# Loading x and layer 0's weights inside the first attention's loop, and merged weights in the last attention

### What is the reference?

```
for b in range(32):                     # layer 0: no Wo, scale 1/16; layer 3: out = (p @ v) @ Wo.T + bo, scale 1/4
    xn = (x[b] - mean(x[b])) / sqrt(var(x[b]) + 1e-5)
    q, k, v = xn @ Wq + bq, ctx[b] @ Wk + bk, ctx[b] @ Wv + bv
    p = softmax(q @ k.T * scale)
    x[b] = x[b] + tanh(gate) * (p @ v)  # layer 3: tanh(gate) * out
# layer 0's feed-forward uses w_gate, w_up, w_down rounded to 4 bits, one scale for each block of 32
```

### Which lines change?

`phase_start` and `phase_ln(k, "ln0")` are gone. Their work is done inside `phase_one_head_attention`: x is loaded in groups of 8 chunks, one for each of the first sequences, statistics and norms are made some sequences ahead, and the feed-forward weights are loaded, rounded and turned at sequences 3 to 24. The reciprocal root is a power on GpSimd. GpSimd also splits the normalised x into f16 halves ahead of the turn; TensorE turns both halves by matmuls with an f16 identity, and ScalarE copies both out. The attention of layer 3 is rewritten on the plan of the first one: Wq and Wk merged, Wv and Wo merged, all products in three f16 terms.

```diff
-                phase_start(k, (a["L0_wg"], a["L0_wu"], a["L0_wd"]))
-                phase_ln(k, "ln0")
                 phase_one_head_attention(k, "att0", 0, ..., 1.0 / 16, (a["L0_wg"], a["L0_wu"], a["L0_wd"]), wT)
+    TURN, CUT, EVERY = 9, 1, 6
+        XG, LEAD = 8, 2
# sync: weights, gates first, then in the loop
+                    if b < 2:
+                        load_x(b)
...
+                    if b >= 2 and b < k.NC // XG:
+                        load_x(b)
+                    if b in (2, 6, 10):
+                        sp.dma_start(w4[b // 4], q4[b // 4]).then_inc(w4_loaded[b // 4], 16)
# tensor
                 def turn_x(n):
-                    pe.wait_ge(xln_ready, (n + 1) * SC)
-                    wait(pe, xT_ready, n)
-                    turn(ps_xT, xln).then_inc(x_turned, 1)
+                    pe.wait_ge(x_split, n + 1)
+                    wait(pe, xT_ready, 2 * n)
+                    for part, out in enumerate((ps_xT, ps_m)):
+                        for h in range(DH):
+                            for c in range(SC):
+                                mm = nc.tensor.matmul(out[...], xp[part][...], eye[:, :], ...)
+                    mm.then_inc(x_turned, 1)
# scalar
+                def x_out(n):          # was: x_high on ScalarE, x_low on DVE
+                    act.wait_ge(x_turned, n + 1)
+                    wait(act, scored, n - 1)
+                    for part, ps in enumerate((ps_xT, ps_m)):
+                        a.activation(xTp[n % 2][part][:, :], ps[:, :], ACT.Copy).then_inc(xT_ready, 1)
# gpsimd
+                def split_x(n):
+                    pool.wait_ge(xln_ready, (n + 1) * SC)
+                    wait(pool, x_turned, n)
+                    pool.tensor_tensor(xp[0][:, :], xln[:, :], zero[:, :], ALU.add).then_inc(xh_ready, 1)
+                    pool.wait_ge(xh_ready, n + 1)
+                    pool.tensor_tensor(xp[1][:, :], xln[:, :], xp[0][:, :], ALU.subtract).then_inc(x_split, 1)
+                def root(g):
+                    pool.wait_ge(ln_step, 8 * (g + 1) - 1)
+                    pool.tensor_tensor(k.rstd[:, g * XG:(g + 1) * XG], m2[:, :], fixed[-0.5][:, :], ALU.pow).then_inc(ln_root, 1)
                 for n in range(NB):
                     ...                # the two operations that split the context
+                    if n == 0:
+                        root(0)
+                        split_x(0)
+                    if (n + LEAD) * SC % XG == 0 and (n + LEAD) * SC < k.NC:
+                        root((n + LEAD) * SC // XG)
+                    if on(n + 1):
+                        split_x(n + 1)
                     ...                # add_bias(n - 1)
+                    i, at = divmod(n - CUT - 2, EVERY)
+                    if 0 <= i < 3 and at == 2:
+                        w4_divide(i)
+                    if 0 <= i < 3 and at == 5:
+                        w4_multiply(i)
# vector, ahead of the loop: input_statistics for 4 sequences, norms(0), shifts(0); in the loop
+                    for ahead in ((2 * n + 4, 2 * n + 5) if n < 3 else (n + 7,)):
+                        if on(ahead):
+                            input_statistics(ahead)
...
+                    if at == 3 and g < k.NC // XG:
+                        norms(g)
+                    i, at = divmod(n - CUT - 2, EVERY)
+                    if 0 <= i < 3 and at == 0:
+                        w4_scales(i)
+                    if 0 <= i < 3 and at == 3:
+                        w4_round(i)
# phase_attention_with_output, ahead of its loop (the loop is then that of the first attention, without store and w4)
+                pe.wait_ge(w_loaded, NW)
+                # ps_m = Wk Wq and the two bias products, as in the first attention
+                for m in range(DH):
+                    for h in range(DH):
+                        mm = nc.tensor.matmul(ps_v[:, m * D:(m + 1) * D], Wv[...], Wo[:, h * D:(h + 1) * D], start=h == 0, stop=h == DH - 1)
+                mm.then_inc(merged, 1)
```

More of the change, by code:

```diff
@@ L77 @@
     pass
[L81 to L157, removed]
@@ L223, in turning @@
         def turning(n):
-            return divmod(n - 2, GROUPS) if 2 <= n < 2 + 3 * GROUPS else None
+            i, g = divmod(n - TURN, EVERY)
+            return (i, g) if 0 <= i < 3 and g < GROUPS else None
         def sources(i, g):
@@ L241, in phase_one_head_attention @@
         xTp = [parts() for _ in range(2)]
-        kp, pTp = (parts() for _ in range(2))
+        kp, pTp, xp = (parts() for _ in range(3))
+        eye = ph.sb("eye", [P, P], F16)
         negmax, rowsum, rs = ph.sb("negmax", [P, SC]), ph.sb("rowsum", [P, SC]), ph.sb("rs", [P, SC])
@@ L264, in _, with load_x @@
                     sp.dma_start(dst[:, :], src).then_inc(w_loaded, 16)
+                sp.dma_start(k.gates[:, :], k.g_all).then_inc(g_loaded, 16)
+                def load_x(g):
+                    sp.dma_start(k.X[:, g * XG * D:(g + 1) * XG * D].rearrange("p (c d) -> p c d", d=D),
+                                 xd[:, g * XG:(g + 1) * XG, :]).then_inc(x_loaded[g], 16)
                 def store(b):
@@ L313, in turn_x @@
                 def turn_x(n):
-                    pe.wait_ge(xln_ready, (n + 1) * SC)
-                    wait(pe, xT_ready, n)
-                    turn(ps_xT, xln).then_inc(x_turned, 1)
+                    pe.wait_ge(x_split, n + 1)
[3 more added lines that the diff above has]
+                            for c in range(SC):
+                                mm = nc.tensor.matmul(out[:, h * S + c * P:h * S + (c + 1) * P], xp[part][:, c * D + h * P:c * D + (h + 1) * P],
+                                                      eye[:, :], start=h + c == 0, stop=h + c == DH + SC - 2, skip_group_check=True)
+                    mm.then_inc(x_turned, 1)
+                pe.wait_ge(consts, 4)
                 pe.wait_ge(w_loaded, 16 * 6)
@@ L328, in _ @@
                 mm.then_inc(merged, 1)
+                pe.wait_ge(wl_ready, 1)
+                keys(0)
+                keys_left(0)
+                turn_x(0)
+                turn_x(1)
+                pe.wait_ge(wl_ready, 2)
+                for n in range(NB + 1):
+                    if on(n):
+                        pe.wait_ge(k_ready, (n + 1) * DH)
+                        pe.wait_ge(xT_ready, 2 * (n + 1))
+                        wait(pe, p_ready, n * SC)
+                        rows(ps_s, xTp[n % 2], kp).then_inc(scored, 1)
+                    if on(n - 1):
+                        pe.wait_ge(pT_ready, n)
+                        pe.wait_ge(v_ready, n)
+                        wait(pe, x_added, (n - 1) * SC)
+                        rows(ps_o, pTp, vp[(n - 1) % 2]).then_inc(summed, 1)
+                    if on(n + 1):
+                        keys(n + 1)
+                    if on(n):
+                        pe.wait_ge(p_ready, (n + 1) * SC)
+                        wait(pe, pT_ready, n)
+                        turn(ps_pT, p).then_inc(p_turned, 1)
+                        wait(pe, v_ready, n)
+                        rows(ps_v, ctxp[n % 2], Wvp, range(1))
+                    if on(n + 1):
+                        keys_left(n + 1)
+                    if on(n):
+                        rows(ps_v, ctxp[n % 2], Wvp, range(1, SC)).then_inc(v_done, 1)
+                    if on(n + 2):
+                        turn_x(n + 2)
+                    if on(n) and turning(n):
+                        i, g = turning(n)
+                        pe.wait_ge(w4_ready, i + 1)
+                        wait(pe, w4l_ready, i * GROUPS + g)
+                        for at, src in enumerate(sources(i, g)):
+                            mm = nc.tensor.transpose(ps_w4[:, at * P:(at + 1) * P], w4[i][:, src:src + P], k.ident[:, :])
+                        mm.then_inc(w4_turned, 1)
@@ new lines, in _, with layernorm, k_high, k_low @@
+            @block.scalar
+            def _(act):
+                a = nc.scalar
+                def layernorm(n):
+                    act.wait_ge(ln_ready, n * SC // XG + 1)
+                    wait(act, x_split, n)
+                    for j in range(SC):
+                        at = n * SC + j
+                        a.activation(xln[:, j * D:(j + 1) * D], cols(k.X, at * D, D), ACT.Identity, bias=cols(shift, at, 1),
+                                     scale=cols(k.rstd, at, 1)).then_inc(xln_ready, 1)
+                def x_out(n):
[3 more added lines that the diff above has]
+                        a.activation(xTp[n % 2][part][:, :], ps[:, :], ACT.Copy).then_inc(xT_ready, 1)
+                def k_high(n):
+                    act.wait_ge(k_done, n + 1)
+                    wait(act, scored, n)
+                    for h in range(DH):
+                        a.activation(kp[0][:, h * S:(h + 1) * S], ps_k[:, h * S:(h + 1) * S], ACT.Identity,
+                                     bias=Bkq[:, h:h + 1]).then_inc(kh_ready, 1)
+                def k_low(n):
+                    act.wait_ge(k_left, n + 1)
```

(159 more changed lines are left out.)

448 lines of the change are left out of this document (194 added, 254 removed).

### What does the profiler show before the change?

How to read it: one execution, slowest core, us unless ns; L and a number is a source line. 1 busy time by engine, 2 the same in 40 slices (tenths; PEclk the granted TensorE clock), 3 DMA queues, 4 the chain that set the end, 5 groups by cost and what they waited for, 6 DMA issues and landing times. The chain is left out here.

```text
span 1740.7 us, 26473 instructions; the slowest of 8 cores (1726.3 to 1740.7 us)
## 1 busy us (share of the span) xinstructions
PE 1402.0 (81%) x9486; PEld 943.8 (54%) x9486; DVE 1279.8 (74%) x2332; ACT 925.0 (53%) x1485; POOL 383.0 (22%) x429
## 2 busy tenths in 40 slices
PE   0598997899899689969968299985865899667698
PEld 0477886455443244458855178872333687436455
DVE  7477888699799979967778378886956855385553
ACT  0477785677477768877716244434543332165121
POOL 4254553000000000023240168771003001002000
PEclk9999999899999899989989699997977897598699
DMA  8221221343345455688958377756000000000000
GB/s 247 70 74 62 75 85 49 121 170 121 133 157 182 167 176 180 200 283 295 303 177 266 116 195 201 193 146 198 35 1 25 14 14 1 0 1 25 1 1 24
DMA packets 106945, 208.26 MB, mean 120 GB/s; under 512 B 14016, under 2 KB 51904, under 8 KB 105792
## 3 DMA queue, kind: packets, MB, share of 16 engines
q1 hardware_dynamic: 106816, 206.58, 37.4%
HBM read 133.07 MB, written 73.40 MB: 119 GB/s over the span
## 5 line engine op out<-in xcount | busy, mean ns | idle before, releaser
L1018 PE MATMUL q4c_ps_u<-X,wuT_high 128*128 128x512 f16 x384 | 115.4, 382 | 18.1 <-PEq L72 18.1
L1018 PE MATMUL q4b_ps_u<-X,wuT_high 128*128 128x512 f16 x384 | 115.5, 383 | 8.4 <-PEq L72 4.7
L1018 PE MATMUL q4a_ps_g<-X,wgT_high 128*128 128x512 f16 x384 | 115.6, 383 | 1.2 <-ACT X L1112 1.2
L2288 DVE TENSOR_REDUCE hmax<-q8a_ps_h 128x2 f32<-128x1024 f32 x64 | 75.2, 1219 | 5.5 <-PE q8a_ps_h L2202 5.2
L1561 PE MATMUL q4d_ps_d<-wdT_high,uq 128*128 128x256 f16 x384 | 66.3, 278 | 16.0 <-DVE uq L1506 16.0
L2012 ACT ACTIVATE mlstm_E<-mlstm_ps_a 128x512 f32<-128x512 f32 x96 | 57.2, 596 | 37.1 <-PE mlstm_ps_a L1950 21.4
L1018 PE MATMUL q4a_ps_g<-X,wgT_low 128*128 128x512 f16 x192 | 73.4, 382 | 0.0
L1018 PE MATMUL q4c_ps_u<-X,wuT_low 128*128 128x512 f16 x192 | 73.3, 382 | 0.0
L1018 PE MATMUL q4b_ps_u<-X,wuT_low 128*128 128x512 f16 x192 | 73.3, 382 | 0.0
L2079 DVE TENSOR_TENSOR mlstm_C<-mlstm_ps_qk,mlstm_E 128x512 f32<-128x512 f32 x96 | 65.4, 682 | 10.1 <-PE mlstm_ps_qk L1971 8.5
L1018 PEld LDWEIGHTS q4c_ps_u<-X,wuT_high 128*128 128x128 f16 x384 | 37.7, 98 | 64.4 <-issue 19.7
(11 more groups left out here) (630 smaller groups left out, 4320.8 us busy)
## 6 DMA issues: line engine op xcount, KB each, us to landing
units<-q4a_gate SPq DMA_DIRECT2D x24, 512.0 KB, 2.6
q4b_gate<-units SPq DMA_DIRECT2D x24, 512.0 KB, 4.3
units<-q4b_gate SPq DMA_DIRECT2D x24, 512.0 KB, 4.9
q4c_prod<-units SPq DMA_DIRECT2D x24, 512.0 KB, 4.4
units<-q4c_prod SPq DMA_DIRECT2D x24, 512.0 KB, 5.2
q4d_o<-units SPq DMA_DIRECT2D x24, 512.0 KB, 7.3
values<-q4d_vp SPq DMA_DIRECT2D x32, 260.0 KB, 4.7
mlstm_va<-values SPq DMA_DIRECT2D x32, 260.0 KB, 3.6
```

The costliest lines, as they stand in the source:

```text
L1018: mm = nc.tensor.matmul(out[:, b * TB:(b + 1) * TB], weights[:, h * H0 + j * P:h * H0 + (j + 1) * P], xp[:, (part * DH + h) * TB:(part * D ...
L2288: v.tensor_reduce(k.hmax[:, :].rearrange("p (f n) -> p f n", f=FC)[:, j:j + PAIR, c], ps_h[:, at:at + PAIR * TB].rearrange("p (f t) -> p f ...
```

### What were the times without the change?

| | |
|---|---|
| median of 3 runs | 1741.87 us (1738.8 to 1786.36) |
| profiled execution, its own time | 1742.43 us |
| its span on the slowest core | 1740.7 us (cores 1726.3 to 1740.7) |
| busy share | PE 81%, DVE 74%, ACT 53%, POOL 22% |
| granted TensorE clock, mean of each core | 0.914 to 0.923 |

### Did it help?

New time over old: 1.0186, so slower.

The changed kernel takes 1778.04 us (median of 4 runs; lowest 1774.29), and the ratio to the kernel before is 1.0186, 95% interval [1.0127, 1.0245]: 1.9% slower, clear of noise, while the interval leaves open whether it is more or less than 2%. The profiled execution took 1774.29 us, 31.9 us more in the span than before.

A forecast was written before the change was run, and what follows sets the result against it. The prediction took TensorE to bound the loop, with GpSimd becoming as long. From 1742 us, minus 43 (start), plus 9 (loop) and minus 8 (last attention) gave 1700 us, range 1680 to 1723.

The forecast's parts named there:

- The start: Before the first attention's first scores: weights loaded first, landed at about 10 us, scores near 31 instead of 73.9 us, minus 43 us.
- The loop: First attention's 32 sequences: about 6.4 us each plus some 20 us, 225 us against 217, taken as plus 9 us.
- GpSimd as the limit: In the loop, GpSimd's work per sequence grows from 3.8 to 6.2 us plus hand-overs, becoming as long as TensorE, without slack.
- The forecast's case against itself: GpSimd's splits and weight passes stall TensorE, loop loses 25 us, last attention gains nothing: 1724 us; within 2% had chance 0.34.
- The shorter turns: In the loop, TensorE's turns in f16 are shorter, which gives nothing once GpSimd bounds.
- The last attention: Layer 3's attention: four sequences from about 11 to 7 us each, longer merge gives back some 8 us: minus 8 us.

### Why was the prediction wrong?

**The start: right in size.** It was forecast that the first scores would come near 31 us instead of 73.9, since the attention's weights no longer stand behind all of x. They came at 34.5 us, 39 us earlier (43 forecast). Inside that sum two errors partly cancel: TensorE could begin at 7.9 us, where 10 was forecast for the weights, and took 26.6 us from there instead of 21. It waits 5.2 and 4.7 us there for GpSimd's splits of the first two sequences' x, and the forecast had counted the first alone.

**The loop: wrong, and the main cause of the result.** It was forecast to go from 217 to 225 us, since GpSimd would fill up to TensorE's length, while "DVE has 5.5 us for each [sequence] and stays below that". It went to 292 us. The main cause of the slower kernel is the preparation of x and of the weights, put into VectorE's fixed list ahead of what TensorE needs next. The failed step is that sentence on VectorE: the work that moved to it was not added up, and its order was taken to cost nothing. VectorE's busy time in the loop rose from 177 to 230 us: 20.5 us of input statistics, 21.7 us of norms and 15.6 us of rounding came, 21.0 us of the x split went, and some instructions became longer. That is 7.2 us for each of 32 sequences, more than the 6.4 us in which TensorE does one, and 8.2 us in sequences 3 to 8. But the sum is the smaller part of the loss: 230 us of work is 13 us more than the old loop's 217, and the loop lost 75. Taken by stretches, with the busier of TensorE and VectorE in each, it is 238 us (21.1 from 37.1 to 66.7 us, 49.4 to 122.2, 135.9 to 293.8, 31.8 to 326.0), where the kernel before took 215 between the same points: an estimate of some 24 us. The rest is engines waiting on each other. VectorE works through a fixed list, and the moved pieces were put at its end, ahead of what TensorE needs next. TensorE idled 25.1 us for the low half of the turned weights (3.4 us before) and 27.3 us ahead of the product of p and v (6.4 us before); with the first of these low halves moved to the front of the list, and nothing removed, the loop took 265 us instead of 292, with 229 us of VectorE's work against 230. With the rounding left out it took 264 us, with the statistics and norms made ahead of the loop 245 us. In the plain sequences at the end, with none of these pieces, the changed kernel still needs 6.4 us each, as the kernel before does. (The forecast read 6.25 us a sequence from eight sequences in 50 us; the row maxima there stand 6.4 us apart.)

**GpSimd as the limit: wrong.** It was forecast that GpSimd, with two splits for each sequence, would bound the loop. With the split, its f16 turn and the copies alone added to the kernel before, the loop took 217.7 us against 217.0 and the kernel 1.0020 [0.9981, 1.0059] of the time before. With the rest of the change but without the split, the loop took 280 us. The forecast's case against itself named that same engine, at 25 us of loss in the loop: the direction was right, the engine and the size were not. GpSimd's split has a price only beside the other pieces, 12 us of the loop; by which path was not tried.

**The shorter turns: half right.** It was forecast that f16 turns, though shorter, would give nothing. They gave nothing, but because they aren't shorter: from the first of the 8 f16 matmuls to the next instruction's start it is 0.44 us (305.45 to 305.89), and from the first of the 4 f32 transposes before it was 0.44 us too (244.70 to 245.14).

**The last attention: right in sign, wrong in its steps.** Minus 8 us was forecast, from 11 us down to 7 us a sequence and 8 us for a longer merge. It gave 2.6 us. The sequences didn't get shorter: their row maxima (one VectorE instruction a sequence) stand 11.2 us apart on average (1621.8 to 1655.5 us), and stood 11.3 us apart (1585.3 to 1619.3). The first of them comes 3.7 us later behind the attention's start, not 8, and what was won, 6.0 us, lies behind the last of them. The mechanism of the loop shows here too. ScalarE makes the high half of an expert weight (3.61 us from 1635.23), then VectorE the low half, at the end of its list and ahead of the low half of v:

```profile
...
1638.87 4.57 DVE L927 SCALAR_TENSOR_TENSOR L_w_low<-raw_L_w,L_w_high 128x4096 f16<-128x4096 f32 x1 [3.65 <-ACT L_w_high L822]
1643.36 0.68 DVE L895 TENSOR_TENSOR att_halves_low<-att_ps_v,att_halves_high 128x512 f16<-128x512 f32 x1
```

and TensorE's next product is late by 7.26 us:

```profile
...
1644.14 0.37 PE L689 MATMUL att_ps_o<-att_halves_high 128*128 128x256 f16 x1 [7.26 <-issue]
```

That matmul starts as the low half of v ends (1644.04 us). The kernel before splits these weights inside the attention too. What the attention would take with that piece elsewhere was not tried.

**The clock.** The prediction did not reckon with TensorE's clock. The granted clock of the loop was 1.00 before and 0.91 after. It was higher again in the variants with fewer stalls: 0.94 with the one instruction moved, 0.94 without the rounding, 0.97 with the norms made ahead of the loop. After a pause of 5.3 us 12 matmuls took 2.77 us instead of 1.47, at a granted clock of 0.50. The Trainium skill ("TensorE: Matmul & The Clock Gate", Part 1) says that the array runs at 1.2 GHz after it has been idle and at 2.4 GHz when busy; the trace agrees, 2.77 us against 1.47 us. No run set the clock apart from the pauses, but two windows give an estimate: 1920 matmuls of the loop took TensorE 207.4 us at a clock of 1.00, with GpSimd's split alone in the old kernel, and 1923 took 230.4 us in the changed one. So some 23 of the 75 us are slower matmuls, and some 51 us are pauses (61.5 us idle against 10.3).

Taken together: 39 us won at the start, 75 us lost in the loop, 3 us won in the last attention, 1 us elsewhere, 32 us lost.

### What carries over to other kernels?

Before work is moved from a prologue into a loop, add it up for every engine that gets some, not for the one that looks critical: here VectorE went from 5.5 to 7.2 us a sequence in a loop of 6.4 us, and to 8.2 us in the sequences that carried most. Then place it, for the sum was the smaller part of the loss (some 13 to 24 of 75 us, by an estimate): on an engine with a fixed order, extra work belongs behind the instruction that another engine waits for. Moving one such instruction to the front of the list was worth 27 us, and removed no work.

A move out of the prologue gains what the prologue waited, and pays what the loop can't hide; here the load of x, its statistics and norms, taken back out of the loop, shortened it by 47 us and lengthened the start by 36.4 us.

### What did the runs show of the hardware that was not expected?

Some small VectorE instructions become several times longer while GpSimd works. In the changed kernel the squaring of `att_diff`, 128x8, starts on VectorE at 158.47 us, takes 1.02 us, and ends as an instruction of GpSimd does. These are GpSimd's lines in the timeline there (start, us):

```profile
...
158.32 1.15 POOL L443 TENSOR_TENSOR uq<-uq 128x512 f16<-128x512 f32 x1
160.06 2.29 POOL L416 TENSOR_TENSOR rstd<-att_m,att_c 128x8 f32<-128x8 f32 x1 [0.59 <-DVE att_m L491]
```

The same squaring takes 0.17 us at 49.90 us, where GpSimd waits. So it is with all seven of the loop: 1.01 to 1.03 us in the five that start while such a GpSimd instruction runs, 0.17 us in the two that don't. The row-sum scaling, 128x2 with one tensor as input, had a mean of 214 ns before, 651 ns with GpSimd's split alone, and 592 ns in the changed kernel, 12 us more over the loop. The reciprocal right before it on VectorE kept 149 to 153 ns throughout, so this depends on the instruction. The Trainium skill ("GPSIMD Engine Reference", Specifications) says that the two engines share their way to SBUF, and that VectorE's instructions with two SBUF inputs contend; the trace agrees for `att_diff` (two inputs, 1.02 against 0.17 us).

The reciprocal root of 8 columns, as a power on GpSimd, takes 1.65 to 2.29 us (mean 1.74 us), longer than a 128x512 subtraction there (1.16 us).
